# A two-block transformer kernel: a new order of all steps, expert weights split one by one, another chain from X to the first products

**Trace summary.** The page is one execution under the profiler, slowest core; times in us unless marked ns, Lnnn a source line. Parts: engine busy times, 40 slices in busy tenths (PEclk is TensorE's granted clock), DMA queues, the critical chain, the costliest instruction groups (busy, mean ns, idle before and its releaser), DMA issues.

```text
span 239.5 us, 5238 instructions; the slowest of 8 cores (231.8 to 239.5 us)
## 1 busy us (share of the span) xinstructions
PE 207.8 (87%) x1819; PEld 163.3 (68%) x1819; DVE 170.0 (71%) x541; ACT 147.1 (61%) x389; POOL 80.2 (33%) x103
## 2 busy tenths in 40 slices
PE   7299985989898968898999999995699989999980
PEld 5287774986767756566767679672468877888870
DVE  0636982648979459799889878978854767877833
ACT  2365761528687415897588968985585484555640
POOL 1293000455340821003250047029001444465561
PEclk9869995899999999999999999999779999999996
DMA  4893499994000016000003025100000000000000
GB/s 106 181 178 119 55 119 232 200 202 81 3 3 0 3 47 240 0 4 0 3 1 99 4 53 177 66 3 3 0 3 0 0 3 1 3 0 0 26 0 23
DMA packets 9562, 13.40 MB, mean 56 GB/s; under 512 B 2480, under 2 KB 7056, under 8 KB 9536
## 3 DMA queue, kind: packets, MB, share of 16 engines
q1 hardware_dynamic: 9248, 12.54, 24.1%
q10 hardware_dynamic: 288, 0.52, 1.0%
HBM read 12.27 MB, written 0.79 MB: 55 GB/s over the span
## 4 chain that ended last, share of the span: by engine, by line
PE 58%; DVE 22%; issue 7%; ACT 6%; DMA 2%; POOL 2%; DVEq 0%; POOLq 0%; ACTq 0%
PE shared L662 6%; PE outs L753 5%; PE shared L535 5%; PE turned L735 4%; PE shared L536 4%; PE scores L719 4%; PE shared L537 3%; PE outs L640 3%; DVE e L1061 3%; DMA X<-in_x 2%; PE scores L535 2%; PE turned L623 2%; PE scores L610 2%; PE scores L537 2%; PE scores L536 2%
## 5 line engine op out<-in xcount | busy, mean ns | idle before, releaser
L1283 POOL TENSOR_TENSOR h_lo<-pT,h_hi 128x256 fp32r<-128x256 f32 x34 | 24.6, 740 | 34.9 <-ACT h_hi L970 34.7
L932 ACT ACTIVATE e<-e,neg_max 128x256 f32<-128x256 f32 x64 | 31.7, 504 | 6.6 <-DVE neg_max L1061 6.6
L899 ACT ACTIVATE pT<-turned 128x512 f32<-128x512 f32 (+1 forms) x48 | 26.2, 594 | 7.4 <-PE turned L735 4.2
L535 PE MATMUL shared<-xT_hi,w_hi 128*128 128x256 f32 x64 | 21.4, 334 | 3.6 <-DVE xT_lo L1014 1.2
L1061 DVE CUSTOM_DVE_ANT_0 e<-scores,bias 128x256 f32<-128x256 f32 x64 | 23.2, 419 | 1.8 <-PE scores L719 1.5
L1073 DVE TENSOR_SCALAR e<-e,inv_sum 128x256 f32<-128x256 f32 x64 | 21.0, 371 | 1.1
L735 PE MATMUL turned<-ident,e 128*128 128x128 f32 x128 | 18.4, 287 | 2.6 <-DVE e L1073 2.5
L719 PE MATMUL scores<-kT,qT 64*128 64x256 f32 x128 | 19.1, 418 | 1.0 <-DVE neg_max L1061 1.0
L536 PE MATMUL shared<-xT_lo,w_hi 128*128 128x256 f32 x64 | 19.3, 302 | 0.6 <-issue 0.6
L735 PEld LDWEIGHTS turned<-ident,e 128*128 128x128 f32 x128 | 14.8, 146 | 7.2 <-DVE e L1073 4.5
L753 PE MATMUL outs<-pT,v 128*64 128x256 f32 x128 | 18.0, 409 | 1.4 <-ACT pT L899 1.4
(11 more groups left out here) (199 smaller groups left out, 564.6 us busy)
## 6 DMA issues: line engine op xcount, KB each, us to landing
bias<-line_scratch SPq DMA_DIRECT2D x8, 384.0 KB, 12.3
raw<-in_w_qkv SPq DMA_DIRECT2D x10, 256.0 KB, 9.3
raw<-in_experts SPq DMA_DIRECT2D x3, 576.0 KB, 4.3
raw<-in_experts SPq DMA_DIRECT2D x2, 768.0 KB, 4.6
w_out<-in_w_out SPq DMA_DIRECT2D x2, 512.0 KB, 4.3
raw<-in_w_qkv ACTq DMA_DIRECT2D x2, 256.0 KB, 5.9
line_scratch<-ffn_hT SPq DMA_DIRECT2D x1, 511.0 KB
X<-in_x SPq DMA_DIRECT2D x2, 128.0 KB, 7.0
```

The source lines that it names most:

```text
L535: pe.matmul(out, a_hi[:, a_cols], b_hi[:, b_cols], start=True, stop=False)
L899: act.activation(pT[0:rows, b, part], turned[0:rows, part], ACT.Copy).then_inc(ready.sem, 1)
L932: ins = act.activation(part, part, ACT.Exp, bias=neg_max[:, b, c:c + 1], scale=-1.0, accum_out=prob_sum[:, b, c:c + 1])
L1283: pool.tensor_tensor(h_lo[:, g % RING, :], h[:, g % 3 * SEQ:(g % 3 + 1) * SEQ], h_hi[:, g % RING, :].bitcast(F32), ALU.subtract).then_inc( ...
```

**Timings so far.**

| | before |
|---|---|
| time, median of 3 runs | 240.54 us (240.37 to 241.04) |
| the profiled execution's own time | 241.26 us |
| its span, slowest core (core 0) | 239.5 us |
| spans of the other cores | 231.8 to 236.6 us |
| mean granted TensorE clock, core 0 | 0.948 |
| PE, DVE, ACT, POOL busy | 87%, 71%, 61%, 33% |
| chain that ended last | PE 58%, DVE 22%, issue 7%, ACT 6% |

**Computes.**

```python
x = L0_attn_x                                   # (16, 256, 128)
x = _layernorm(x + _L0_attn_ref(x, ...))        # rmsnorm, qkv, windows of 64 keys + 16 memory keys, softmax, w_out
x = _layernorm(x + _L0_ffn_ref(x, ...))         # fp4 quantised x and weights, silu(gate) * up, down
x = _layernorm(x + _L1_attn_ref(x, ...))        # 16 heads, relative bias, softmax over 256 keys
x = _layernorm(x + _L1_ffn_ref(x, ...))         # mixture of 16 experts and one shared
...
def _L1_ffn_ref(x, gate_w, expert_bias, w_gate, w_up, w_down, shared_gate_w, shared_up_w, shared_down_w):
    scores = jax.nn.sigmoid(jnp.einsum('bsd,ed->bse', x, gate_w))
    _, inds = jax.lax.top_k(scores + expert_bias, 8)
    selected = jnp.take_along_axis(scores, inds, axis=-1)
    selected = selected / selected.sum(axis=-1, keepdims=True) * 2.826
    combine = jnp.einsum('bske,bsk->bse', one_hot(inds), selected)
    h = silu(jnp.einsum('bsd,eid->bsei', x, w_gate)) * jnp.einsum('bsd,eid->bsei', x, w_up)
    y = jnp.einsum('bsed,bse->bsd', jnp.einsum('bsei,edi->bsed', h, w_down), combine)
    return y + shared expert
```

**Modification.** Eight things are changed together.

- Every step gets a new place in the timetable.
- The expert weights are split one expert at a time (17 steps of 384 columns) in place of five chunks of 1,152 or 1,536 columns. The loads keep the five chunks.
- The weights of the first and second attention lie in `raw` in the order half, part in place of part, half.
- The square sum of X is one operation per tile with the constant in it, so GpSimd does only the power; scaling is a step of its own (`scale`), and each tile's transpose waits for its own scaled tile.
- 13 warming products in place of 5.
- The routing weights are padded from 48 to 80 rows for the broadcast product.
- The norms add epsilon on VectorE in place of GpSimd.
- Experts 9 to 12 overwrite the attention weights of half 0 and may now be split once the projections of that half are done; 13 to 16 those of half 1. Before, both chunks waited for the last projection.

```diff
+SPLIT = PARTS * EXPERTS
+ROUTED = 80
...
-    return part * 2 + half
+    return half * 3 + part
+
+
+def source(c):
+    half, part = divmod(c, 3)
+    return slice((part * 2 + half) * CHUNK, (part * 2 + half + 1) * CHUNK)
...
-        "we": each(range(len(E_CHUNKS))), "turn2": each(seqs), "gates": each(seqs), "route": each(seqs, ROUTE_STEPS),
+        "we": each(range(ALL)), "turn2": each(seqs), "gates": each(seqs), "route": each(seqs, ROUTE_STEPS),
...
-    "rms": (0, 8),
-    "turn0": (4, 15),
-    "w0": (1, 2, 5, 9, 12, 13),
-    "qk0": (6, 7, 10, 11, 17, 18, 19, 20, 39, 53, 56, 59, 61, 64, 84, 86),
-    "we": (189, 216, 221, 252, 253),
-    "route": (247, 251, 256, 262, 269, 275, 306, 310, 318, 330, 342, 345),
+    "rms": (0, 16),
+    "scale": (1, 25),
+    "turn0": (5, 33),
+    "w0": (2, 3, 6, 11, 12, 21),
+    "qk0": (7, 8, 9, 10, 17, 18, 19, 20, 43, 55, 58, 61, 63, 79, 80, 85),
+    "we": (193, 204, 205, 206, 207, 208, 225, 226, 227, 233, 261, 262, 267, 287, 291, 292, 293),
+    "route": (251, 257, 268, 275, 279, 280, 320, 328, 340, 342, 357, 358),
...
-WARMING = 5
+WARMING = 13
...
+        def chunk_with(n):
+            return next(k for k, (_, end) in enumerate(E_CHUNKS) if n < end)
+
+        def expert_cols(n):
+
+            k = chunk_with(n)
+            at = chunk_cols(k).start + (n - E_CHUNKS[k][0]) * E_COLS
+            hi, lo, n = (w2_hi, w2_lo, n) if n < E_FIRST else (w_hi, w_lo, n - E_FIRST)
+            to = slice(n * E_COLS, (n + 1) * E_COLS)
+            return slice(at, at + E_COLS), hi[:, to], lo[:, to]
...
-                        pe.wait_ge(*x_in_ready.after(("rms", s)))
+                        if kind == "turn0":
+                            pe.wait_ge(*x_in_ready.after(("scale", s), n + 1))
...
-                        mm = pe.transpose(to[0:PARTS * EXPERTS, n * P:(n + 1) * P], parts[:, t, :], ident16[:, :])
+                        mm = pe.transpose(to[0:ROUTED, n * P:(n + 1) * P], parts[:, t, :], ident16[:, :])
...
-                    k = at[0]
-                    first, (src, hi, _) = E_CHUNKS[k][0], chunk_cols(k)
-                    act.wait_ge(we_loaded[k], 16)
-                    if first == 0:
+                    n = at[0]
+                    src, hi, _ = expert_cols(n)
+                    act.wait_ge(we_loaded[chunk_with(n)], 16)
+                    if n == 0:
 
                         act.wait_ge(*normed.after(("norm_ffn0", SEQS - 1)))
-                    if first == E_FIRST:
-
-                        act.wait_ge(*bank_full.after([x for x in bank_full.steps if x[0] in ("qk1", "v1")][-1]))
+                    if n in (E_FIRST, E_FIRST + 4):
+                        half = (n - E_FIRST) // 4
+                        act.wait_ge(*bank_full.after([x for x in bank_full.steps if x[0] in ("qk1", "v1") and x[2] == half][-1]))
...
-                    dve.tensor_tensor(x_in[:, cols], X[:, cols], X[:, cols], ALU.mult).then_inc(squared.sem, 1)
-                    dve.wait_ge(*squared.after(step))
-                    dve.tensor_reduce(square_sum[:, n], x_in[:, cols].rearrange("p (t d) -> p t d", d=P), AX, ALU.add)\
-                       .then_inc(squares.sem, 1)
-                    dve.wait_ge(*rms_ready.after(step))
+                    dve.sem_inc(passed, 1)
                     for t in tiles_of(s):
-                        ins = dve.tensor_scalar(tile_of(x_in, t), tile_of(X, t), rms_scale[:, t:t + 1], None, ALU.mult)
-                    ins.then_inc(x_in_ready.sem, 1)
+                        ins = dve.tensor_tensor_reduce(tile_of(x_in, t), tile_of(X, t), tile_of(X, t), 1.0, P * RMS_EPS,
+                                                       ALU.mult, ALU.add, square_sum[:, t:t + 1])
+                    ins.then_inc(squares.sem, 1)
+                elif kind == "scale":
+                    dve.wait_ge(*rms_ready.after(("rms", *at)))
+                    for t in tiles_of(at[0]):
+                        dve.tensor_scalar(tile_of(x_in, t), tile_of(X, t), rms_scale[:, t:t + 1], float(P) ** 0.5,
+                                          ALU.mult, ALU.mult).then_inc(x_in_ready.sem, 1)
...
+                    n = slice(norm_tiles(step)[0], norm_tiles(step)[-1] + 1)
+                    dve.wait_ge(*moments_ready.after(step))
+                    dve.tensor_scalar(var_eps[:, n], moments[:, n, 1], LN_EPS, None, ALU.add).then_inc(var_ready.sem, 1)
...
-                    pool.tensor_scalar(mean_square[:, n], square_sum[:, n], 1.0 / P, RMS_EPS, ALU.mult, ALU.add)\
-                        .then_inc(mean_ready.sem, 1)
-                    pool.wait_ge(*mean_ready.after(step))
-                    pool.tensor_tensor(rms_scale[:, n], mean_square[:, n], minus_half[:, n], ALU.pow).then_inc(rms_ready.sem, 1)
+                    pool.tensor_tensor(rms_scale[:, n], square_sum[:, n], minus_half[:, n], ALU.pow).then_inc(rms_ready.sem, 1)
...
-                    src, hi, lo = chunk_cols(at[0])
+                    src, hi, lo = expert_cols(at[0])
...
-                    pool.wait_ge(*moments_ready.after(step))
-                    pool.sem_inc(passed, 1)
-                    pool.tensor_scalar(var_eps[:, n], moments[:, n, 1], LN_EPS, None, ALU.add).then_inc(var_ready.sem, 1)
```

More of the change, by code:

```diff
@@ L110, in all_steps @@
     return {
-        "rms": each(seqs), "mem": each(range(2)), "turn0": each(seqs), "w0": each(chunks), "qk0": pairs, "v0": half_tiles,
+        "rms": each(seqs), "scale": each(seqs), "mem": each(range(2)), "turn0": each(seqs), "w0": each(chunks), "qk0": pairs, "v0": half_tiles,
         "S0": half_tiles, "E0": half_tiles, "T0": half_tiles, "V0": half_tiles, "O0": half_tiles, "P0": each(tiles),
@@ L135 @@
 TIMETABLE = {
-    "rms": (0, 8),
-    "mem": (3, 25),
[15 rows of a table removed]
[L153 to L159, removed]
[13 rows of a table removed]
-    "gates": (246, 303),
-    "route": (247, 251, 256, 262, 269, 275, 306, 310, 318, 330, 342, 345),
-    "combT": (276, 359),
[3 rows of a table removed]
-    "mix": (282, 283, 292, 293, 299, 300, 309, 313, 322, 323, 333, 338, 341, 347, 356, 357, 358, 367, 368, 371,
[8 rows of a table removed]
+    "rms": (0, 16),
+    "scale": (1, 25),
+    "mem": (4, 47),
[15 rows of a table added]
+    "gate": (95, 96, 150, 152),
+    "upper": (99, 100, 157, 158),
+    "qh": (104, 105, 106, 109, 110, 111, 116, 117, 160, 162, 164, 165, 168, 169, 173, 174),
+    "hT": (124, 125, 183, 184),
+    "down": (126, 187),
+    "norm_ffn0": (127, 189),
+    "line": (26,),
[13 rows of a table added]
+    "gates": (253, 319),
+    "route": (251, 257, 268, 275, 279, 280, 320, 328, 340, 342, 357, 358),
+    "combT": (285, 371),
[3 rows of a table added]
+    "mix": (296, 297, 305, 307, 309, 317, 318, 326, 334, 335, 345, 346, 353, 361, 368, 372, 373, 382, 392, 393, 394,
[8 rows of a table added]
 }
@@ L266, in network @@
         neg_max, inv_sum, prob_sum = sb("neg_max", [P, 2, 8]), sb("inv_sum", [P, 2, 8]), sb("prob_sum", [P, 2, 4])
-        square_sum, mean_square, rms_scale = (sb(x, [P, TILES]) for x in ("square_sum", "mean_square", "rms_scale"))
+        square_sum, rms_scale = (sb(x, [P, TILES]) for x in ("square_sum", "rms_scale"))
         minus_half, warm = sb("minus_half", [P, TILES]), sb("warm", [P, 1])
@@ L273, in network @@
         gate_w, expert_bias = sb("gate_w", [P, EXPERTS]), sb("expert_bias", [P, EXPERTS])
-        combT = sb("combT", [PARTS * EXPERTS, TOKENS], BF16)
+        combT = sb("combT", [ROUTED, TOKENS], BF16)
         RC = QT * EXPERTS
@@ L280, in network @@
         total, inv_total = sb("total", [P, SEQS, QT]), sb("inv_total", [P, SEQS, QT])
-        parts = sb("parts", [P, TILES, PARTS * EXPERTS], BF16)
+        parts = sb("parts", [P, TILES, ROUTED], BF16)
         silu, prod = e[:, 0, 0:3 * SEQ], e[:, 1, 0:3 * SEQ]
@@ L308, in network @@
         w2_hi, w2_lo = (sb(x, [P, E_FIRST * E_COLS], F32R) for x in ("experts_hi", "experts_lo"))
-        pick = sb("pick", [PARTS * EXPERTS, EXPERTS * P], BF16)
+        pick = sb("pick", [ROUTED, EXPERTS * P], BF16)
         h_hi, h_lo = sb("h_hi", [P, RING, SEQ], F32R), sb("h_lo", [P, RING, SEQ], F32R)
@@ L337, in network @@
         mem_k_placed = marks("mem_k_placed", ("mem",))
[L338 to L342, removed]
+        half_set, ones_set, zeros_set, table_loaded, ffn_padded, parts_padded = (
+            sem(x) for x in ("half_set", "ones_set", "zeros_set", "table_loaded", "ffn_padded", "parts_padded"))
+        squares, rms_ready = marks("squares", ("rms",)), marks("rms_ready", ("rms",))
+        x_in_ready = marks("x_in_ready", ("scale",), QT)
         TURNS = ("turn0", "turn1", "turn2")
@@ L444, in chunk_cols @@
             first, end = E_CHUNKS[k]
-            size = (end - first) * E_COLS
             at = (k % 2) * 3 * CHUNK
-            hi, lo, base = (w2_hi, w2_lo, 0) if first < E_FIRST else (w_hi, w_lo, E_FIRST)
-            to = slice((first - base) * E_COLS, (end - base) * E_COLS)
-            return slice(at, at + size), hi[:, to], lo[:, to]
```

(42 more changed lines are left out.)

**Effect.** The edit saved 4.5% of the run time.

| | before | after |
|---|---|---|
| time, median | 240.79 us (4 runs) | 229.73 us (228.67 to 231.31, 4 runs) |
| ratio, 95% interval | | 0.955 (0.950 to 0.960) |
| profiled execution, its own time and span | 241.26 us, 239.5 us | 230.02 us, 228.2 us |
| mean of the 8 core spans | 236.3 us (7 executions) | 224.8 us (4 executions) |
| mean granted clock of the cores | 0.962 | 0.985 |

A forecast was written before the change was run, and what follows sets the result against it. The prediction took the kernel as bound by the chain TensorE heads, broken at the start and the last attention stage's routing: 240.5 - 1.7 (start) - 3.0 (stalls) - 1.7 (clock) + 1.5 (allowance) = 235.6 us, range 230.5 to 240.0.

The forecast's parts named there:

- the eighty rows of the broadcast change nothing, since columns set its time: Broadcast product of the routing weights: padding to eighty rows was claimed to change nothing, so no gain was counted.
- The routing: Last attention stage: single-expert splits let VectorE in between GpSimd's operations, giving back 3.0 us and 1.7 of the clock's 3.4.
- VectorE's stalls: Last attention stage: of 4.0 us lost while GpSimd subtracts long expert chunks, 3.0 us are given back.
- The start: Kernel start: thirteen warming products end near 10 us, then query and key groups run at full clock; net 1.7 us won.
- The reading of the clock: Kernel start: five warming products and first real products run at the lower clock; TensorE busy some 5.3 us before it rose.
- The shortened chain from X: Kernel start: the longer warming delays the transposes of X by about 0.7 us and hides the shortened X chain.
- The allowance for the new order: Whole kernel: 1.5 us added for waits the new order opens elsewhere, or gains a later wait swallows.

**Why the prediction was wrong: the way was right, the rows of the broadcast were priced at nothing.**

The prediction was 235.6 us; the kernel took 229.73, ratio 0.955 (0.950 to 0.960).

**The main cause of the outcome** is that two hold-ups went. GpSimd's long split operations no longer held VectorE's routing: by the mean of the eight cores, the last attention stage, with the routing, fell from 40.1 to 35.0 us. And the mixture of experts fell from 48.0 to 43.6 us, about half of it because the broadcast of the routing weights has 80 rows. Forecast and result part above all in the mixture: 4.9 us were forecast in all, without any from it.

**The step that failed: "the eighty rows of the broadcast change nothing, since columns set its time".** The columns do set the length of the product's own record, 0.27 us at 48 and at 80 rows. What they do not set is the cost of having it among products of 128 rows. From the product before the broadcast to the second one after it, it is 0.75 us with 48 or 64 rows and 0.47 us with 80. Putting 80 rows alone into the old kernel took 2.0 us off the mixture stage; putting 48 back into the new one cost 2.3 us, and 64 rows cost 2.2 us. The Trainium skill (TensorEngine Tiling (Array Packing), Key Properties) states that changing the tiling mode drains TensorE, and lists forms of 128, 64 and 32 rows. The start-to-start times agree, with 0.28 us for a way in and out. The trace of before had it in the starts: 0.21 us from the product before to the broadcast and 0.20 us from the broadcast to the product behind, where 0.12 is usual, though TensorE counted as fully busy there. The number of rows stood in the trace as 48*128. The whole mixture stage was left out of the sum; TensorE was up to 12.00 of 12 us busy in it.

**The other half of the mixture stage**, 46.0 to 43.6 us at equal 80 rows, is the order and the norms' addition on VectorE, which were not tried apart, so its cause is open. 0.5 us of it is seen at the tail: from the last products to the issue of the last store it is 3.8 us and was 4.4.

**The routing: the mechanism was right, and its size was met with the help of the order.** The prediction gave 3.0 us for VectorE's stalls and 1.7 for the clock, together 4.7; the stage gave 5.1. GpSimd's split operations of 3.4 us held VectorE's two-input operations of 0.19 us until they ended (1.53 and 2.86 us), TensorE waited 2.5 us, and its clock was lower for a while on all eight cores (0.72 to 0.75 over 12 us on six of them). The Trainium skill (SBUF — State Buffer, SBUF: two separate sides) calls the pair of ports that VectorE and GpSimd share an exclusive lock, held for the whole operation. The traces agree: with whole chunks put back into the new order a pair of 0.62 us took 3.55 us and ended 0.4 us after GpSimd, while in the kernel before operations that read one input from PSUM kept their 0.42 us beside GpSimd's. Single experts in the old order gave 2.1 us, though the clock was 1.00 on all eight cores; the new order (with 80 rows) and whole chunks gave 0.9 us; both together 5.1. So the pieces are worth 2.1 us in the old order, where eight in a row still held ScalarE for 3.4 us, and 4.2 us in the new one, which scatters them. That 4.7 came near 5.1 is in part luck: the sum did not know that the pieces need the order. On three cores of the changed kernel the clock was still 0.86 over 12 us, and they took 1.2 us longer in this stage than the five others.

**The start: the clock rose, and next to nothing came of it.** The prediction priced thirteen warming products at 1.7 us, 2.2 for the clock less 0.5 for the later start, though it had put that delay at 0.7. They ended between 8.6 and 9.6 us, not near 10, and the first real products ran at the full clock on six of eight cores. The first real product started at 10.7 us (mean) where it was 9.9 before, and the first value projection at 14.5 where it was 15.2: 0.7 us won and not 1.7. With five put back into the new kernel that projection started at 15.1 us, but from 20 us on only 0.3 us of the lead was left, in part because four of the eight cores with thirteen had waited 0.25 to 1.0 us for ScalarE or GpSimd. At the first norm nothing was seen of it, 48.5 us with five against 48.7, in means that are good to about 1 us. The step that failed was to take a gain at 16 us for one at the end, without asking which wait comes last in that stage. The reading of the clock missed something too. On core 0 of the kernel before it had already been up after the five products, and was down again when the first real products ran; in between TensorE was busy 0.25 of 3.00 us (the clock is the third column from the end):

```profile
6.50:9.50 3.00, 0.25 (x2) 0.20 (x2) 1.69 (x5) 1.11 (x2) 0.89 (x2) 1.00 0.73 180
10.00:16.40 6.40, 5.57 (x25) 5.57 (x26) 2.15 (x7) 3.93 (x10) 4.47 (x8) 0.50 1.13 192
```

The shortened chain from X is hidden either way: by thirteen warming products, or with five by gamma's load, on which the transposes waited on six of eight cores, until 7.1 to 9.0 us.

**The allowance for the new order: its size was met in one stage, its sign was wrong over all.** 1.5 us were set aside as a loss. The attention of sequence 0 in the second layer did become 1.5 us longer, but the FFN before it became 0.6 us shorter, and the mixture 2.4 us shorter beyond the rows of the broadcast (with the norms' addition).

**What stays open.** The stretch up to the first norm took 49.5, 51.0 and 52.6 us in the three kernels with the old order, and 48.2 to 49.2 in the five with the new one. The means, 51.0 and 48.6, fit a gain of 2.4 us, but the cores of one execution spread by 4 to 10 us there, and no run shows the reason; warming shows none beyond this spread. In every kernel TensorE stands up to 4.4 us on some cores, released by nothing that the trace shows, in the attention product between 33 and 40 us while the weights are loading (before, core 0):

```profile
33.99 0.92 PE L640 MATMUL outs<-v,pT 80*64 80x65 f32 x24
38.52 0.70 PE L640 MATMUL outs<-v,pT 80*64 80x65 f32 x8 [3.62 <-issue]
```

On that core the clock was 0.50 from 38.5 to 42 us. In the changed kernel core 1 stood longest, 3.2 us, took 51.4 us to the first norm and was the slowest; core 4 did not stand, and took 46.3 us. So these stands, with the lower clock that follows some of them, go a long way to choosing the slowest core.

**The sum.** From the FFN of sequence 1 in the first layer to the last store there are four stages: that FFN, the second layer's attention of either sequence, and the mixture. They give -0.6 + 1.5 - 5.1 - 4.4 = -8.6 us. The mean core span fell by 11.5 us (236.3 to 224.8) over all executions, and by 9.5 us between the two profiled ones; the rest lies ahead of these stages, where single profiles don't resolve it.

**What to carry to other kernels.**

Look at the rows that the trace writes beside each product (48*128), and at the start-to-start times around it: here a pair of products of 48 or 64 rows in a stream of full ones cost 0.28 us of TensorE, and rows of zeros up to 80 took that away. Other shapes were not tried. Cut an operation that GpSimd runs beside VectorE into pieces, and scatter them: a held operation waited for the operation that GpSimd had under way, up to 3.4 us, and eight pieces in a row still held ScalarE's queue for 3.4 us. Price a gain at the start by what comes last at the end of that stage, and compare stages over all cores when the slowest core is a matter of chance.

**What the runs showed of the hardware that was not expected.**

- 64 rows behave as 48 do: 0.75 us around a broadcast pair, 0.47 us with 80 rows, for the same record lengths (0.27 us).
- A TensorE that counts as busy 12.00 of 12 us can still lose 2 us in 48: its records overlap (0.28 us long, 0.12 us from start to start), so a gap of 0.1 us between starts does not show as idle time.
- GpSimd's subtraction held a two-input operation of 32 columns (2.86 us) and a one-input scaling of 256 columns (two in 3.55 us), but not one with an input in PSUM (0.42 us) nor a replacement of matches over 16 columns (0.16 us).
- With eight pieces of 1.0 us back to back, VectorE's small operations took 0.31 and 0.46 us: it got in between pieces.
- Three cores of one kernel with a clock of 0.86 over 12 us took 1.2 us longer in that stage than five with 1.00.
